# A graph network's edge loop on TensorE: the one-hot product moved between the first and the second layer

### What does this kernel compute?

```python
edge_features = jnp.concatenate([x[row], x[col], radial], axis=-1)
h = silu(edge_features @ Wm1 + bm1)
h = silu(h @ Wm2 + bm2)
messages = h @ Wm3 + bm3
out = jax.ops.segment_sum(messages, col, num_segments=x.shape[0])
u = silu(jnp.concatenate([x, out], axis=-1) @ Wu1 + bu1)
u = u @ Wu2 + bu2
u = silu(u @ Wi1 + bi1)
return u @ Wi2 + bi2
# outside: x = _layernorm(x + _L0_gnn_ref(...))
```

### What was edited?

In each of TensorE's steps the calls of `sum_hot` stand behind the first layer and ahead of the second, in place of at the step's end. What is computed, and what the other engines do, is the same.

```diff
 
                 if loops(h) or h < H:
                     first_layer(h, g2, g4, k)
+                if k >= 2 and (loops(h) or h < SLOTS):
+                    sum_hot(g4, k - 2)
+                if k == 0 and (loops(h) or h == H - 2):
+                    sum_hot(g4 - 1, HOT_PARTS - 1)
                 if loops(h) or 1 <= h <= H:
                     second_layer(h - 1, (k - 1) % SLOTS)
                 if k % 2 == 0 and later(h, 4):
...
                     update_b(early_run, n)
                 if n is not None and k == 5:
                     update_c(early_run, n)
-                if k >= 2 and (loops(h) or h < SLOTS):
-                    sum_hot(g4, k - 2)
-                if k == 0 and (loops(h) or h == H - 2):
-                    sum_hot(g4 - 1, HOT_PARTS - 1)
```

### Where does the old version spend its time?

How to read it: one execution, slowest core, us unless ns; L and a number is a source line. 1 busy time by engine, 2 the same in 40 slices (tenths; PEclk the granted TensorE clock), 3 DMA queues, 4 the chain that set the end, 5 groups by cost and what they waited for, 6 DMA issues and landing times.

```text
span 958.9 us, 22497 instructions
## 1 busy us (share of the span) xinstructions
PE 922.0 (96%) x6158; PEld 793.1 (83%) x6158; DVE 808.8 (84%) x1416; ACT 604.4 (63%) x1082; POOL 701.1 (73%) x748
## 2 busy tenths in 40 slices
PE   6899999999999999999999999999999999999994
PEld 5578888888888888888888888888888788888893
DVE  5799898898898888889888878878878889889884
ACT  2677666666666666666665665665665666666653
POOL 6677777777777777777777777777777777777742
PEclk8999999999999999999999999999999999999995
DMA  9743444444444444434443444444444444434412
GB/s 213 231 128 108 122 115 123 110 108 124 123 111 110 120 121 117 120 107 113 125 120 98 121 116 103 123 110 107 123 108 111 122 106 113 121 107 115 118 39 69
DMA packets 67153, 112.60 MB, mean 117 GB/s; under 512 B 19657, under 2 KB 43482, under 8 KB 67134
## 3 DMA queue, kind: packets, MB, share of 16 engines
q1 hardware_dynamic: 37934, 59.02, 22.0%
q0 software_dynamic: 23424, 48.02, 20.4%
q10 hardware_dynamic: 5776, 5.34, 2.2%
HBM read 106.51 MB, written 5.79 MB: 117 GB/s over the span
## 4 chain that ended last, share of the span: by engine, by line
PE 56%; POOL 24%; issue 10%; DMA 3%; DVE 3%; ACT 2%; DVEq 0%; POOLq 0%; SPq 0%; ACTq 0%
POOL rows L545 24%; PE bank L717 14%; PE bank L705 11%; PE bank L726 11%; PE bank L740 11%; PE bank L700 5%; DMA rows<-p_rows,index 3%; PE bank L771 1%; PE bank L606 1%; PE bank L792 1%; DVE src_hot L1265 1%; PE bank L656 1%; DMA xn<-in_x_dram 1%; PE bank L782 1%; PE bank L597 0%
## 5 line engine op out<-in xcount | busy, mean ns | idle before, releaser
L545 POOL DMA_INDIRECT rows<-p_rows,index x716 | 678.6, 948 | 220.6 <-issue 203.3
L963 ACT ACTIVATE th<-bank 128x512 f32<-128x512 f32 x202 | 120.4, 596 | 314.2 <-PE bank L705 314.2
L726 PEld LDWEIGHTS bank<-w2half,h 128*128 128x128 f32 x1612 | 209.5, 191 | 100.6 <-issue 100.6
L1265 DVE TENSOR_TENSOR src_hot<-src_b,bank 128x1536 fp32r<-128x1536 f32 (+1 forms) x175 | 275.3, 1573 | 0.0
L717 PE MATMUL bank<-src_hot,p_high 128*128 128x384 f32 x625 | 227.0, 363 | 1.2 <-DVE src_hot L1265 1.2
L726 PE MATMUL bank<-w2half,h 128*128 128x128 f32 x1612 | 214.6, 276 | 0.4 <-ACT bank L979 0.4
L1286 DVE SCALAR_TENSOR_TENSOR h<-th,bank 128x512 f32<-128x512 f32 x202 | 138.1, 684 | 87.5 <-ACT th L963 83.9
L717 PE MATMUL bank<-src_hot,p_low 128*128 128x384 f32 x625 | 210.8, 337 | 0.0
L740 PE MATMUL bank<-hot,h 128*128 128x64 f32 x1612 | 208.9, 273 | 0.5 <-DVE z L1222 0.5
L705 PE MATMUL bank<-feat,left 128*128 128x512 f32 x404 | 206.3, 592 | 0.0
L740 PEld LDWEIGHTS bank<-hot,h 128*128 128x128 f32 x1612 | 197.4, 193 | 0.7 <-issue 0.7
(11 more groups left out here) (156 smaller groups left out, 496.9 us busy)
## 6 DMA issues: line engine op xcount, KB each, us to landing
near<-rel_rows SPq DMA_DIRECT2D x101, 256.0 KB
near<-in_edge_weight_dram SPq DMA_DIRECT2D x100, 200.0 KB
rows<-p_rows,index POOLq DMA_INDIRECT x716
src_b<-src_rows ACTq DMA_DIRECT2D x25, 192.0 KB
left<-q_rows SPq DMA_DIRECT2D x101, 32.0 KB
p_rows<-p_out SPq DMA_DIRECT2D x6, 256.0 KB, 3.5
q_rows<-q_out SPq DMA_DIRECT2D x6, 256.0 KB
out_dram<-p_out SPq DMA_DIRECT2D x5, 256.0 KB, 2.8
```

Of the source, the lines that this page charges most:

```text
L545: nc.gpsimd.indirect_dma_start(rows[:, s, j, :], None, table, bass.IndirectOffsetOnAxis(ap=index[:, s, j:j + 1], axis=0)).then_inc(gathere ...
L726: mm = nc.tensor.matmul(l2_ps[k][:, j * D:(j + 1) * D], h1[:, k, j * TILE:(j + 1) * TILE], w2half[:, :], start=False, stop=True, skip_grou ...
L963: nc.scalar.activation(th1[:, k % 2, 0:size], pre_bank(h, k)[:, 0:size], ACT.Tanh, scale=0.5)\
L1265: nc.vector.tensor_tensor(src_hot[:, part % 2, 0:len(bs), :], src_b[:, :].rearrange("p (a t) -> p a t", a=1).broadcast_to([P, len(bs), HOT ...
```

### How long did it take before?

| what | value |
|---|---|
| time, median of 3 | 960.34 us |
| the profiled execution: its time, its span | 960.73 us, 958.9 us |
| TensorE busy | 922.0 us, 96% |
| VectorE busy | 808.8 us, 84% |
| GpSimd busy | 701.1 us, 73% (716 gathers, mean 948 ns, each behind about 0.3 us in which nothing is waited for) |
| ScalarE busy | 604.4 us, 63% |
| mean granted TensorE clock | 0.985; 1.00 in every stretch from 24 to 700 us |
| comparisons into src_hot | 175 in 25 rounds, mean 1573 ns |
| chain that ended last | TensorE 56%, GpSimd 24%, issue 10% |

### Faster or slower?

New time over old: 1.3488, so slower.

The changed kernel takes 1293.17 us (median of 4 runs, 1292.47 to 1295.27) beside 960.03 us: the ratio is 1.3488, 95% interval 1.3468 to 1.3508, slower by 333 us. The same instructions run, 22,497 of them. The profiled execution has a span of 1290.6 us at a mean granted clock of 0.963.

A forecast was written before the change was run, and what follows sets the result against it. It took TensorE to set the edge loop's pace, GpSimd's gathers nearly as full, and after the change a loop through three engines. 960 + 305 us gave about 1265, with about 10 for early updates named; range 1180 to 1330.

The forecast's parts named there:

- A ring through three engines, closed once a step, sets the pace: Edge loop: each second layer waits for VectorE's comparison, which hangs on the second layer before; 6.3 us odd, 5.9 even steps.
- Its length, worked out link by link from rows of the kernel before: Edge loop, eight steps: 3 x 6.3 + 3 x 5.9 + 7.1 + 3.7 = 47.4 us against 35.2.
- 25 rounds at 12.2 us more: Edge loop: each of 25 rounds takes 12.2 us more, 305 us in all.
- a lower clock as a worse case: TensorE, idle a quarter of the time, is granted a lower clock than the loop's earlier 1.0; no size or chance given.
- Early updates: Five rounds of the edge loop, where updates stand ahead of the comparison: about 10 us more.
- The opening round should lose less than 12: Opening round of the edge loop: a loss of less than 12 us.
- The sum: Whole kernel: 960 + 305 = about 1265 us.
- The reading that the product starts just in time before the change: Edge loop before: the comparison making src_hot ends at 503.46 us and the one-hot product starts at 503.52.
- The other side: VectorE reaches the comparison early, its wait being backlog and no dependence; the gathers' pace holds, 960 us; given little chance.

### Why was the prediction right, and where its terms were off?

The main cause of the outcome: with the one-hot product ahead of the second layer, each second layer waits for the comparison on VectorE that makes the one-hot matrix. That comparison stands behind the h2 of the step before (VectorE's half of the second silu), and that h2 waits for tanh of the second layer before. TensorE, ScalarE and VectorE then run one after the other instead of side by side, and a step lasts as long as the way round, 5.7 to 6.5 us instead of 4.4. The number that shows it: with TensorE's order as changed and only VectorE's comparison taken from behind h2 to ahead of it, the kernel took 961.04 us, where the changed kernel took 1293.17 and the kernel before 960.03.

- *A ring through three engines, closed once a step, sets the pace.* Right. TensorE's idle time ahead of the product went from 1.2 to 281.3 us, all of it ended by the comparison. A second copy of tanh put in front of h2 cost 137 us in the changed kernel and 3.8 us in the kernel before.
- *Its length, worked out link by link from rows of the kernel before: 47.4 us for a round of eight steps, in which comparison and product come in seven parts.* Right within 1.3%: a round at full clock takes 46.8 us. An even and an odd step together were forecast at 5.9 + 6.3 = 12.2 us and took 5.73 + 6.48. Each of the parts (tanh, h2, comparison, product) was taken at the length that it had before, and each kept it. Two joints between them offset each other: tanh starts 1.09 us behind the second layer's start, taken at 1.26, and in an even step the comparison starts 1.05 us behind h2's start, taken at 0.73. The average round of before, 35.1 us, was taken at 35.2, from one step of 4.40 us; that this one step met the average is luck, as the first eleven plain rounds took 34.4 us and the last seven 36.1 to 36.3.
- *25 rounds at 12.2 us more.* The term is right in size for two reasons that offset each other: at full clock a plain round gained 11.7 us, half a microsecond less than forecast, and the clock, which the sum left at 1.0, more than made that up: the mean gain of a plain round is 12.6. In 11 of 19 plain rounds it fell to its lower level behind the round's longest wait, 2.13 us, and such a round took 1.6 us more, 17 us in all. With work put into TensorE's waits all plain rounds took 46.8 to 47.1 us and the kernel 1272.49 us. The forecast named a lower clock as a worse case but gave it no term.
- *Early updates (node updates in five rounds, whose work on VectorE stands ahead of the comparison): 10 us more.* Nearly right: these rounds gained 14.7 us each, 12.2 plus 2.5, so 12.6 us in all. A slow product stands in each of the five and has a share in this.
- *The opening round should lose less than 12.* This term was missed: up to its seventh part alone it lost 14.3 us. VectorE also makes `p_low`, the second part of the table of node rows, in that round (0.55 to 0.73 us), between h2 and the comparison, and so on the ring. Four of its six links took 6.3 and 7.1 us, 0.6 more than those of other rounds. The first took 7.97 us at the lower clock, and 6.43 with work put into the waits. The sum read that round as if it were like the others.
- *The sum.* Its terms, 960, 305 and 10, make 1275, and it was told as about 1265; the measured time is 28 us above that. By the spans of the two traces the loss is 331.7 us, 26.7 more than the 305 that the sum holds: 12.6 in the rounds with the early updates (10 of them named but not added), 7.9 in the plain rounds, 2.1 in the opening round and 4.1 ahead of and behind the loop. Seen by cause, the lower clock makes about 20 us (20.7 came back with the waits filled), and the plain rounds, at full clock each about 0.5 us shorter than forecast, hide 9 of them.
- *The reading that the product starts just in time before the change, 0.06 us behind its comparison.* This was read off one step and holds for one of the seven products of a round. The others started 0.6 to 1.4 us behind their comparison in most rounds of the loop's first half, and TensorE waited for it 1.2 us in the whole kernel before. No term of the sum hangs on it.
- *The other side, that VectorE only seems late by its own backlog, 960 us.* Its condition was not met: VectorE's idle time ahead of h2 rose from 26.4 to 407.1 us while its busy time stayed the same (808.8 and 806.1 us).

What the reasoning behind the forecast did not see, and a trial did: VectorE's program order carries the ring even where the data do not. With only the four products of the even steps moved, a count of data dependences gave 955 to 985 us; the kernel took 1094.54 us, because VectorE, from the comparison of an even step to that of the next odd one, worked without a pause. With the comparisons for these four products ahead of h2 it took 959.55 us. The Trainium skill (TensorE: Matmul & The Clock Gate, "Architectural detail: the array is 16× 32×32, not 1× 128×128") states that ScalarE's and VectorE's queues are strictly first in, first out; the trace agrees, as the comparison starts behind h2 in every step, though what it needs is there long before: in one step it started at 649.61 us, and the product that had last used its buffer was over at 640.9.

The clock fell behind waits: the mean granted clock was 0.62 over a product behind a wait of 2.13 us, and 1.00 over the same product in another round behind the same wait. The Trainium skill (TensorE: Matmul & The Clock Gate, "HAM oscillation — how this bites in real kernels") tells of a kernel whose TensorE is set back to half rate in each wait for operands and starts its next group slow. The trace agrees in part: here it came in 11 of 19 rounds, not in each, and in the one measured the product started at full clock and slowed about half a microsecond later.

### What carries over to other kernels?

When work is moved forward in one engine's program, look for what it waits for, and follow that back over the other engines: if it ends at an instruction that the moved work now stands ahead of, the engines close a ring. Where the way round is longer than the busiest engine's own work in a step, it sets the step's length (here 5.7 to 6.5 us instead of 4.4), whatever the busy shares say. The length can be added up from rows of the kernel before, but both the data and the program order of each full engine belong in it. A ring can be cut at another engine too: moving the producer forward as well (here the comparison ahead of h2) gave all but about 1.5 of the 333 us back.

### What did the runs show of the hardware?

- The granted clock can fall behind waits of about 2 us that come back in every round, and not in every round alike: of 19 rounds with nearly the same waits (2.13 us the longest), 11 had a slow seventh product and 8 had none. Work that nobody reads, put into these waits, kept the clock up and made the kernel 20.7 us faster (1293.17 to 1272.49).
